# Postnorm layer kernel: second half reordered, x1 turned by DMA, another end

## The diff under test

x1 of tiles 2 to 15 is turned by a DMA transpose instead of TensorE and ScalarE's copy; its waits move to the semaphore of that transfer. The output projection runs three tiles ahead, with alternating PSUM banks, and stands behind the down product: gate, up, down, output projection. The down product has two PSUM places. Tile 14's hidden parts are turned by DMA too, and only tile 15's by TensorE, amid the last down products. ScalarE takes the first silu ahead of its last copy of the attention values. VectorE's two layer norms no longer alternate step by step, and the residual is added in place. The store of the last group of reciprocal sums stands in the block of tile 1 and their load (512 KB) in that of tile 3; before, both followed the first half directly.

```diff
-BY_DMA = NT - 2
+BY_DMA = NT - 1
...
-        hTp = [bank(4).bitcast(F16), bank(6).bitcast(F16)]
-        op = bank(5)[:, 0:D]
-        x1Tp, dp = bank(7).bitcast(F16)[:, 0:2 * D], bank(7)[:, D:2 * D]
+        hTp = [bank(4).bitcast(F16), bank(5).bitcast(F16)]
+        op = [bank(4 if t > 2 and t % 2 else 5)[:, 0:D] for t in range(NT)]
+        x1Tp = bank(7).bitcast(F16)[:, 0:2 * D]
+        dp = [bank(7)[:, 0:D], bank(6)[:, 0:D]]
...
+            def turn_x1(t):
+                sp.wait_ge(x1l_done, t + 1)
+                sp.wait_ge(up, t - 1)
+                sp.dma_start_transpose(x1T[t % 2].rearrange("p a k t -> p (a k) t"), x1hl[t % 2].rearrange("p a n -> p (a n)")
+                                       ).then_inc(x1T_landed[t % 2], 16)
...
+                if i == PAIRS:
+                    turn_x1(2)
...
+            def one(t, u):
+                if 3 <= t + 2 < NT:
+                    turn_x1(t + 2)
+                if t == 1:
+                    store_reciprocals(B * KT - 1, B * KT)
+                if 0 <= t - 1 < BY_DMA:
+                    for a in range(2):
+                        turn_h(t - 1, a)
+                if t == 3:
+                    load_reciprocals(B * KT - 1, B * KT)
+                if exists(t - 3, NT):
+                    sp.wait_ge(zo_done, t - 2)
+                    sp.dma_start(out[(t - 3) * P:(t - 2) * P, :], zo[1 - u]).then_inc(out_stored[1 - u], 16)
...
                 pe.wait_ge(aT_done, t + 1)
-                ge(pe, y_done, t)
+                ge(pe, y_done, t - 1 if t > 2 else t)
                 for kt in range(KT):
-                    mm = pe.matmul(op, aT[u][:, kt, :], wo[:, kt, :], start=(kt == 0), stop=(kt == KT - 1))
+                    mm = pe.matmul(op[t], aT[t % 2][:, kt, :], wo[:, kt, :], start=(kt == 0), stop=(kt == KT - 1))
                 mm.then_inc(o_proj, 1)
+            def turn_last(a):
+                pe.wait_ge((hh_done, hl_done)[a], NT)
+                pe.wait_ge(y_done, NT)
+                for f in range(FT):
+                    tr = pe.transpose(hTp[a][:, f * P:(f + 1) * P], hhl[(NT - 1) % 2][:, a, f * P:(f + 1) * P], eyeh[:])
+                tr.then_inc(hT_ready, 1)
+            def project_down(t, a):
+                if a == 0:
+                    ge(pe, z_done, t - 1)
+                if a == 0 and t == 1:
+                    pe.wait_ge(o_ready, 2 * PAIRS)
+                if t < BY_DMA:
+                    pe.wait_ge(hT_landed[a][t % 2], 16 * (t // 2 + 1))
+                else:
+                    pe.wait_ge(hT_sb[a], 1)
+                for f in range(FT):
+                    mm = pe.matmul(dp[t % 2], hT[t % 2][:, a, f, :], wpT[:, f, :],
+                                   start=(a == 0 and f == 0), stop=(a == 1 and f == FT - 1))
+                if a == 1:
+                    mm.then_inc(down, 1)
...
-                    pe.wait_ge(x1T_sb, t + 1)
+                    if t < 2:
+                        pe.wait_ge(x1T_sb, t + 1)
+                    else:
+                        pe.wait_ge(x1T_landed[u], 16 * (t // 2))
...
+            def one(t, u):
                 if exists(t, NT):
-                    for c in range(F // CH if begun else 0, 2 * F // CH):
+                    for c in range(F // CH if t == 0 else 0, 2 * F // CH):
                         gate_up(t, u, c)
-                if exists(t - 2, NT) and t - 2 >= BY_DMA:
+                if exists(t - 2, NT - 4):
                     for a in range(2):
-                        ge(pe, hT_sb[a], t - 2 - BY_DMA)
-                        pe.wait_ge((hh_done, hl_done)[a], t - 1)
-                        for f in range(FT):
-                            tr = pe.transpose(hTp[a][:, f * P:(f + 1) * P], hhl[u][:, a, f * P:(f + 1) * P], eyeh[:])
-                        tr.then_inc(hT_ready, 1)
-                if exists(t + 1, NT) and not begun:
-                    turn_x1(t + 1, 1 - u)
-                if exists(t + 2, NT) and not begun:
-                    project_out(t + 2, u)
-                if exists(t - 2, NT):
-                    pe.wait_ge(x1T_sb, t + 2 if exists(t + 1, NT) else NT)
-                    ge(pe, z_done, t - 2)
+                        project_down(t - 2, a)
+                if exists(t + 3, NT):
+                    project_out(t + 3)
+                if t == NT - 1:
+                    for n in (NT - 4, NT - 3):
+                        for a in range(2):
+                            project_down(n, a)
+                    project_down(NT - 2, 0)
+                    turn_last(0)
+                    turn_last(1)
+                    project_down(NT - 2, 1)
                     for a in range(2):
-                        if t - 2 < BY_DMA:
-                            pe.wait_ge(hT_landed[a][u], 16 * ((t - 2) // 2 + 1))
-                        else:
-                            pe.wait_ge(hT_sb[a], t - 1 - BY_DMA)
-                        for f in range(FT):
-                            mm = pe.matmul(dp, hT[u][:, a, f, :], wpT[:, f, :],
-                                           start=(a == 0 and f == 0), stop=(a == 1 and f == FT - 1))
-                    mm.then_inc(down, 1)
+                        project_down(NT - 1, a)
...
-            pe.wait_ge(o_ready, 2 * PAIRS)
-            tiles(pe, one)
+            tiles(one)
...
+            def take_silu(t):
+                act.wait_ge(gate, t + 1)
+                ge(act, hid_done, t)
+                act.activation(silu, gu[:, 0:F], ACT.Silu).then_inc(silu_done, 1)
...
+                if t == NT:
+                    act.wait_ge(hT_ready, 1)
+                    act.wait_ge(down, NT - 2)
+                    act.activation(hT[nu][:, 0].rearrange("p f t -> p (f t)"), hTp[0], ACT.Copy).then_inc(hT_sb[0], 1)
...
-                if exists(t + 1, NT) and t != 0:
-                    act.wait_ge(x1T_ready, t + 2)
-                    ge(act, up, t)
-                    act.activation(x1T[nu].rearrange("p a k t -> p (a k t)"), x1Tp, ACT.Copy).then_inc(x1T_sb, 1)
...
+            take_silu(0)
             copy_out(PAIRS - 1, 1)
-            tiles(act, one)
+            tiles(one)
...
+            def residual(t):
+                u, x1 = t % 2, row(resid, t)
+                dve.wait_ge(o_proj, t + 1)
+                dve.tensor_tensor(x1, op[t], x1, ALU.add).then_inc(y_done, 1)
+                dve.wait_ge(y_done, t + 1)
+                dve.bn_stats(st1[:, u], x1).then_inc(stats1, 1)
+                dve.wait_ge(stats1, 2 * t + 1)
+                dve.nop(nofuse=True)
+                dve.bn_aggr(mv1[:, u], st1[:, u]).then_inc(stats1, 1)
+            def layer_norm(t):
+                u, x1 = t % 2, row(resid, t)
+                dve.wait_ge(rs1_done, t + 1)
+                dve.tensor_scalar(x1, x1, mv1[:, u, 0:1], rs1[:, u:u + 1], ALU.subtract, ALU.mult).then_inc(x1_done, 1)
+                dve.wait_ge(x1_done, t + 1)
+                if t < 4:
+                    ge(dve, x1T_ready, t - 1)
+                else:
+                    dve.wait_ge(x1T_landed[u], 16 * ((t - 2) // 2))
+                dve.tensor_scalar(x1hl[u][:, 0], x1, UP, None, ALU.mult).then_inc(x1h_done, 1)
+                dve.wait_ge(x1h_done, t + 1)
+                dve.scalar_tensor_tensor(out=x1hl[u][:, 1], in0=x1, scalar=UP, in1=x1hl[u][:, 0],
+                                         op0=ALU.mult, op1=ALU.subtract).then_inc(x1l_done, 1)
+            def second_residual(t):
+                u = t % 2
+                dve.wait_ge(down, t + 1)
+                ge(dve, zo_done, t - 1)
+                dve.tensor_tensor(z[u], dp[u], row(resid, t), ALU.add).then_inc(z_done, 1)
+                dve.wait_ge(z_done, t + 1)
+                dve.bn_stats(st2[:, u], z[u]).then_inc(stats2, 1)
+                dve.wait_ge(stats2, 2 * t + 1)
+                dve.nop(nofuse=True)
+                dve.bn_aggr(mv2[:, u], st2[:, u]).then_inc(stats2, 1)
+            def finish(t):
+                u = t % 2
+                dve.wait_ge(rs2_done, t + 1)
+                dve.wait_ge(out_stored[u], 16 * (t // 2) + 16)
+                dve.tensor_scalar(zo[u], z[u], mv2[:, u, 0:1], rs2[:, u:u + 1], ALU.subtract, ALU.mult
+                                  ).then_inc(zo_done, 1)
+            def product(t):
+                dve.wait_ge(silu_done, t + 1)
+                dve.wait_ge(up, t + 1)
+                ge(dve, hl_done, t - 1)
+                dve.tensor_tensor(hid[t % 2], silu, gu[:, F:2 * F], ALU.mult).then_inc(hid_done, 1)
+            def low_half(t):
+                u = t % 2
+                dve.wait_ge(hh_done, t + 1)
+                if t >= 2:
+                    dve.wait_ge(hT_landed[1][u], 16 * (t // 2))
+                dve.scalar_tensor_tensor(out=hhl[u][:, 1], in0=hid[u], scalar=inv[:, u:u + 1], in1=hhl[u][:, 0],
+                                         op0=ALU.mult, op1=ALU.subtract).then_inc(hl_done, 1)
+            def one(t, u):
+                if t < NT - 1:
+                    if exists(t - 3, NT):
```

(141 more changed lines are left out.)

79 lines of the change are left out of this document (1 added, 78 removed).

## The program it belongs to

```python
out = softmax(q @ k.T * scale) @ v              # per head; q, k with rotary positions
x1  = layernorm(x + out @ Wo + bo)              # 2048 x 256
gate, up = split(x1 @ ternary(w_gate_up).T)     # 2048 x 1024 each
h   = silu(gate) * up
hn  = h * rsqrt(mean(h * h) + eps)
y   = layernorm(x1 + hn @ ternary(w_proj).T)    # 2048 x 256
```

## Where the time went without the edit

| | value |
|---|---|
| median of three runs | 567.76 us (567.37 to 568.33) |
| the profiled execution's own time; its span | 567.78 us; 566.0 us |
| TensorE busy, whole span | 535.5 us (95%) |
| VectorE busy, whole span | 472.3 us (83%) |
| ScalarE / GpSimd busy | 398.5 us / 210.1 us |
| 500 to 510 us: TensorE, VectorE, ScalarE busy of 10 us | 9.76, 8.74, 6.43 |
| gate and up of tile 3 begin on TensorE at | 464.75 us |
| gate and up of tile 15 begin on TensorE at | 544.10 us |
| the product silu x up of tile 15 begins at | 547.83 us |
| DMA's busy share, 460 to 470 / 500 to 510 us | 0.69 / 0.47 |
| granted clock 550 to 560 us, else 1.00 from 460 us on | 0.66 |

### Profiler output for the unedited kernel

One profiled execution on the slowest core, in us unless ns is written; L12 is line 12 of the kernel. 1 busy time (PEld: TensorE's weight loads), 2 busy tenths in 40 slices (PEclk: granted clock), 3 DMA queues, 4 the chain that ended last, 5 costly groups with the idle time before them and its releaser, 6 DMA issues.

```text
span 566.0 us, 8983 instructions
## 1 busy us (share of the span) xinstructions
PE 535.5 (95%) x2932; PEld 207.1 (37%) x2932; DVE 472.3 (83%) x858; ACT 398.5 (70%) x713; POOL 210.1 (37%) x406
## 2 busy tenths in 40 slices
PE   8975999999999999999999999999999979999985
PEld 3343522332233332333333333333242345566653
DVE  4997999898988989989889898898854288888873
ACT  6444646878888788787887887878778555555551
POOL 0666601253333542434325333321351033443331
PEclk9997999999999999999999999999999999999997
DMA  8969604302203123022130330302200084555630
GB/s 284 358 155 247 154 17 152 65 7 62 62 11 62 27 42 67 7 62 51 23 62 7 61 65 10 62 7 69 66 7 7 10 115 93 94 94 100 107 84 28
DMA packets 55214, 43.31 MB, mean 77 GB/s; under 512 B 35072, under 2 KB 48768, under 8 KB 55168
## 3 DMA queue, kind: packets, MB, share of 16 engines
q1 hardware_dynamic: 55168, 42.75, 32.8%
HBM read 24.45 MB, written 8.52 MB: 58 GB/s over the span
## 4 chain that ended last, share of the span: by engine, by line
PE 78%; DVE 12%; issue 4%; ACT 2%; POOL 2%; DMA 1%; DVEq 0%; POOLq 0%; ACTq 0%
PE psum L534 23%; PE psum L520 22%; PE psum L505 20%; PE psum L593 5%; PE psum L625 3%; PE psum L491 2%; DVE mx L845 2%; DVE resid L825 2%; DVE probs L825 1%; DVE probs L951 1%; PE psum L581 1%; DMA probs<-probs 1%; POOL rs L1102 1%; PE psum L481 1%; PE psum L472 1%
## 5 line engine op out<-in xcount | busy, mean ns | idle before, releaser
L845 DVE TENSOR_REDUCE mx<-psum 128x1 f32<-128x512 f32 x512 | 320.3, 683 | 36.0 <-PE psum L505 34.0
L778 ACT ACTIVATE probs<-psum 128x512 f32<-128x512 f32 x512 | 273.8, 597 | 74.8 <-PE psum L520 73.4
L505 PE MATMUL psum<-stage 96*128 96x512 bf16 x512 | 192.2, 382 | 7.3 <-DVE mx L845 3.8
L520 PE MATMUL psum<-stage 99*128 99x512 bf16 x512 | 192.4, 382 | 1.6 <-ACT probs L778 1.6
L534 PE MATMUL psum<-probs,vst 128*32 128x512 f32 x1024 | 140.5, 605 | 0.0
L520 PEld LDWEIGHTS psum<-stage 99*128 99x128 bf16 x512 | 49.4, 97 | 149.6 <-ACT probs L778 94.3
L505 PEld LDWEIGHTS psum<-stage 96*128 96x128 bf16 x512 | 49.6, 98 | 70.8 <-DVE mx L845 38.8
L593 PE MATMUL psum<-wT,stage 128*128 128x512 bf16 x256 | 58.2, 379 | 1.2 <-ACT osb L733 0.8
L1068 POOL TENSOR_TENSOR tq<-tsign 128x512 bf16<-128x512 bf16 x12 | 13.9, 1157 | 73.3 <-ACT tsign L788 73.3
L754 ACT ACTIVATE stage<-psum 128x1024 f32<-128x1024 f32 x16 | 16.4, 1022 | 33.0 <-PE psum L593 33.0
L534 PEld LDWEIGHTS psum<-probs,vst 128*32 128x32 f32 x1024 | 20.7, 108 | 45.4 <-ACT probs L778 33.8
(11 more groups left out here) (89 smaller groups left out, 519.9 us busy)
## 6 DMA issues: line engine op xcount, KB each, us to landing
stage<-qk_parts SPq DMA_DIRECT2D x32, 192.0 KB, 3.7
stage<-qk_parts SPq DMA_DIRECT2D x32, 128.0 KB, 4.0
qk_parts<-part SPq DMA_DIRECT2D x8, 384.0 KB, 4.9
qk_parts<-wT SPq DMA_DIRECT2D x8, 384.0 KB, 4.8
early<-x_t SPq DMA_DIRECT2D x4, 512.0 KB, 7.8
attn<-w_gu SPq DMA_DIRECT2D x1, 2048.0 KB, 13.0
stage<-qk_parts SPq DMA_DIRECT2D x32, 64.0 KB, 4.0
resid<-x SPq DMA_DIRECT2D x2, 1024.0 KB, 7.0
```

The lines of the kernel that those rows point to most:

```text
L505: pe.matmul(scores[turn_of(m)], qst[0:KROWS, kk, h, t * P:(t + 1) * P], kst[0:KROWS, kk, h, half * CH:(half + 1) * CH], start=True, stop=T ...
L520: pe.matmul(scoresT[bank_of(i, m)], kst[0:KROWS + MROWS, kk, h, key * P:(key + 1) * P], qst[0:KROWS + MROWS, kk, h, c * CH:(c + 1) * CH], ...
L778: act.activation(probs[:, m % 8, :], scoresT[bank_of(i, m)], ACT.Exp, scale=SCALE).then_inc(exp_done, 1)
L845: dve.tensor_reduce(mx[:, h, c // 2, c % 2:c % 2 + 1], scores[turn_of(m)], AX_X, ALU.max).then_inc(sc_used, 1)
```

## Forecast, written ahead of the run

The prediction took TensorE as the bound before, VectorE just behind, and VectorE's chain of about 6.3 us after. Gains of 3 (beginning), 3.6 (middle) and 4 us (end) sum to 10.6, so 557.2; predicted 557.5 us, 80% range 552.5 to 563.5.

## Measured

Faster: a run takes 1.1% less time than it did.

The changed kernel takes 561.12 us (median of 4 runs, 559.96 to 561.93) against 567.57 us of the kernel before (median of 4). The ratio is 0.9889 with a 95% interval of 0.9859 to 0.992, so it is 6.4 us faster. In a later job on the chip, the changed kernel took 560.77 us against 568.47 us, a ratio of 0.9855 (0.9824 to 0.9887). The traced execution of the changed kernel took 559.96 us and has a span of 558.2 us, 7.8 us less than the span before.

What follows compares the result with a forecast made beforehand.

Steps and rivals of the forecast that it cites:

- the beginning: Stretch around the first tiles: early silu 2 us, load put off 2 us, less about 1 us for VectorE; gain 3 us.
- the middle: Tile rounds: x1 transposes leave TensorE, VectorE's chain becomes the bound; gain 0.3 us a tile, 3.6 us over 12 tiles.
- the end: After the last silu x up: tile 14's turn leaves TensorE, last down product sooner; 18.2 us becomes about 14, gain 4 us.
- the x1 transposes: Middle tiles: turning x1 leaves TensorE, 4.3 us busy and 1.6 us waited in about 10.6 tiles; 0.5 us a tile at best.
- a VectorE chain of about 6.3 us: Middle rounds: VectorE's dependent steps, estimated from busy time and small gaps, become the bound instead of TensorE's 6.61 us a tile.
- VectorE loses its alternation: Middle rounds: without alternated layer norms VectorE's chain of about 6.3 us becomes the bound, leaving a gain of 0.3 us a tile.
- the first silu taken early: Beginning: second tile's gate waited for attention copy, table load and first silu in a row; silu first gains 2 us.
- the load of reciprocals put off: Beginning: first turned hidden parts took 7.20 us beside the 512 KB load; putting it off gains 2 us.
- what the late load costs: Beginning: the late load holds up tile 8's normalisation, and VectorE may lose about 1 us.
- The strongest way to the other side: Tile rounds: a third DMA transpose makes low (hidden) parts land in 7.20 us; rounds some 7.6 us, time 573 us.

## Looking back

### Why the prediction was right about the direction and off in its parts

The prediction was 557.5 us with a range of 552.5 to 563.5; measured were 561.12 us, 6.4 us faster instead of 10.3. It had three terms. That the time lies in the range is partly luck: the beginning missed by 7.2 us (a gain of 3 us was expected, a loss of 4.2 us came), and the middle and the end together gave 4.4 us more than was counted (12.0 instead of 7.6).

**Main cause of the measured gain.** In the traces the changed kernel is 7.8 us shorter. From the product silu x up of tile 13 to the end it is 7.7 us shorter, between tile 4 and tile 13 it is 4.3 us shorter, the first product comes 0.7 us sooner, and 4.9 us are lost in one wait for a late load. The largest part is the end, and 4.8 us of it are the last two rounds: with the down products of tiles 12 and 13 put back they were 2.9 us longer, with x1 put back on TensorE 1.6 us. The single edit worth most is VectorE's order, as VectorE sets the round from tile 4 to tile 11. A tile's statistics go from VectorE to GpSimd and come back as a reciprocal deviation 0.98 us later; the new order of the two layer norms puts all of the second one's residual (1.01 us) there, and from 480 to 530 us VectorE waited for nothing and was busy 47.26 of 50 us (before 43.85). With only this order undone, the changed kernel took 567.83 us instead of 560.77 and its rounds 7.0 us instead of 6.25.

These 7.1 us are what the order is worth in the changed kernel, not what it gained over the kernel before. That one alternated too, but had one more instruction (the normalisation, 0.42 us) inside the trip, and waited there 0.42 us a round in a trip of 1.20 us. Its rounds took 6.34 us when that was VectorE's only wait, and 6.86 us when VectorE waited for the up product as well, which was every second round. So of the 0.36 us that an average round is shorter, 0.09 us is the order's balance against the rounds of 6.34 us, and the greater part, 0.26 us, is the wait for TensorE that no longer comes. What took that wait away is open. It stayed away with x1 put back on TensorE and with the output projection put back ahead of the down product; that x1 is normalised a tile earlier than before was not undone in any run.

**The middle: right in size, wrong in its source.** The prediction took the 0.5 us a tile of the x1 transposes off TensorE and then let a VectorE chain of about 6.3 us be the bound; it expected 0.3 us a tile and 3.6 us in 12 tiles. The bound was right: rounds were 6.25 us, and nine of them gave 4.27 us. But relieving TensorE was not what it took. With x1 put back on TensorE, rounds stayed at 6.25 us; with the output projection put back ahead of the down product they stayed too (560.81 us). And "VectorE loses its alternation" was counted as a cost alone: it did add about 0.36 us a round to VectorE's work and gaps, but it took away the wait for GpSimd. x1 by DMA is worth about 2 us, nearly all of it behind tile 11, where VectorE has less to do. TensorE was busy 49.32 of 50 us in the changed kernel and still was not the bound. The Trainium skill, "Perfetto Trace Analysis", section "Identifying the Most-Contended Engine", says that occupancy is a fair measure for VectorE, but that TensorE's matmul busy share is a poor one of how close it is to its limit. This case agrees: from 490 to 520 us TensorE was busy 29.77 of 30 us without the x1 transposes and 29.81 us with them, in rounds of the same length.

**The beginning: the term that failed.** The prediction counted 2 us for the first silu taken early, 2 us for the load of reciprocals put off, and minus 1 us for what the late load costs: a gain of 3 us. Measured up to tile 4 was a loss of 4.2 us. The cost of the late load was mis-sized, 1 us instead of 4.9, the wait of VectorE at tile 8's normalisation: the load is issued only behind tile 2's turned hidden parts and took 6.70 us to land. The prediction had seen the wait and taken it for small. With the load issued two tiles earlier and nothing else changed, the kernel took 556.97 us, 4 us less; that alone would have put the time at the prediction. Putting the load off did give what was counted: before, TensorE waited 1.04 us for tile 0's turned parts and tile 3's product 1.79 us for TensorE; that round took 8.02 us and now takes 6.25, also with the load issued two tiles earlier. The early silu gave nothing. It did start 1.4 us earlier (447.57 instead of 448.97 us), but the product silu x up then waited 0.70 us for TensorE and came only 0.7 us earlier. The copy of the attention values that the silu had overtaken came 1.56 us later, the issue of an x1 transpose (1.33 us) stood ahead of its moves, and the row sums behind them held VectorE for 2.1 us ahead of tile 1's product, which stood at 455.54 us against 454.65 before. Tile 3's product was 0.7 us earlier in all.

**The end: right in kind, larger than predicted.** The prediction expected 4 us behind the last product of silu and up; there it was 18.17 - 15.26 = 2.9 us. From tile 13 on it was 7.72 us, because the last two rounds were shorter too, 8.2 us instead of 13.0, which the prediction did not count. With the down products of tiles 12 and 13 put back ahead, the kernel took 562.56 us and these two rounds 11.1 us; with x1 back on TensorE they took 9.8 us. Neither made the stretch behind the last product longer (14.80 and 15.26 us), so the 2.9 us won there were not tested. They hold tile 14's turn by DMA, and they hold a clock. In the kernel before the 16 matmuls of a down product took 1.91 us at 547.55 us, with a granted clock of 1.00, and 3.57 us at 553.48 us, where the clock was 0.66 on average (550 to 560 us); in the changed kernel it was 1.00 up to 555 us. From these rows I estimate 1.7 us for that one down product at the lower clock. How the 2.9 us split is open.

**The strongest way to the other side did not come.** The prediction let the hidden parts land in 7.20 us with a third transpose per tile, for rounds of 7.6 us. From 480 to 530 us they landed in 3.1 us (median), as before, the x1 transposes in 2.4 us, with the DMA share at 0.61 instead of 0.51. The 7.20 us had been a transfer beside the 512 KB load, and with the load put beside tile 1's turn one round was 1.06 us too long.

### What to carry to other kernels

Where an engine's program hands a small value to another engine and needs it back, measure that trip in the trace and put at least as much of its own independent work behind the hand-over: here 0.98 us of trip and 1.01 us of work, and undoing it cost 7.1 us. Weigh against it that dependent steps side by side leave gaps, here about 0.35 us a round. Before counting what an engine is relieved of, look at which engine has no wait in a round; the relief of another is worth something only in rounds where the first is short. A transfer that is moved later, out of a collision, needs its time to landing, not its time of issue, ahead of the first user: the collision was worth 1 to 2 us, and the lateness cost 5.

### What the runs showed of the hardware that was not expected

A third DMA transpose a tile did not lengthen the other two: the hidden parts still landed in 3.1 us (median), with the DMA share at 0.61 instead of 0.51. Two GpSimd instructions on 128 x 1 values, the sum and the power, took 0.22 and 0.56 us and with the hand-overs 0.98 us, over twice the 0.42 us that VectorE takes for 128 x 256 values. The first of the two took 0.43 us in the kernel before, and the trip 1.20 us; there the VectorE addition beside it read both its inputs from SBUF, where in the changed kernel the addition beside it reads one from PSUM. No run changed that by itself.
